# Position bias of the second attention on two engines, and a reordered rounding in the feed-forward

**Trace summary.** How to read it: one execution, slowest core, us unless ns; L and a number is a source line. 1 busy time by engine, 2 the same in 40 slices (tenths; PEclk the granted TensorE clock), 3 DMA queues, 4 the chain that set the end, 5 groups by cost and what they waited for, 6 DMA issues and landing times. The chain is left out here.

```text
span 3911.5 us, 59522 instructions
## 1 busy us (share of the span) xinstructions
PE 3321.3 (85%) x16554; PEld 1774.6 (45%) x16554; DVE 2585.4 (66%) x5778; ACT 2054.3 (53%) x2985; POOL 979.5 (25%) x1116
## 2 busy tenths in 40 slices
PE   3889898888888899998588888888888877799999
PEld 1344444444443576676233333333333333566766
DVE  5456555555553899997366656566666663799997
ACT  2344444444443333332288878888888887233333
POOL 3345444445441222222110110011101100122222
PEclk9789888899897899999688989798899996899999
DMA  3454544544541111111533333333333330111111
GB/s 111 114 139 128 148 124 124 148 124 131 143 112 55 37 47 46 43 48 50 171 100 91 100 87 105 98 87 105 107 91 100 93 100 25 41 47 42 48 46 40
DMA packets 257677, 351.13 MB, mean 90 GB/s; under 512 B 25808, under 2 KB 148560, under 8 KB 257616
## 3 DMA queue, kind: packets, MB, share of 16 engines
q1 hardware_dynamic: 247376, 333.61, 30.3%
q10 hardware_dynamic: 10240, 16.79, 1.7%
HBM read 180.43 MB, written 150.99 MB: 85 GB/s over the span
## 5 line engine op out<-in xcount | busy, mean ns | idle before, releaser
L652 DVE CUSTOM_DVE_ANT_0 b_s_ps<-b_s_ps,b_table 128x512 f32<-128x512 f32 x1024 | 690.2, 716 | 401.2 <-PE b_s_ps L913 383.7
L646 DVE TENSOR_REDUCE a_top<-a_s_ps 128x2 f32<-128x256 f32 (+3 forms) x512 | 422.5, 825 | 341.7 <-PE a_s_ps L922 338.8
L784 ACT ACTIVATE a_probs<-a_st_ps 128x1024 f32<-128x1024 f32 (+3 forms) x512 | 348.2, 700 | 479.2 <-PE a_st_ps L943 457.3
L784 ACT ACTIVATE b_probs<-b_st_ps 128x1024 f32<-128x1024 f32 x512 | 519.7, 1015 | 152.0 <-PE b_st_ps L943 150.4
L773 ACT ACTIVATE b_st_ps<-b_table 128x1024 f32<-128x1024 f32 x512 | 526.3, 1028 | 14.3
L913 PE MATMUL b_s_ps<-b_k_stack,b_q_stack 48*128 48x512 f32 x1024 | 258.9, 502 | 221.4 <-DVE b_top L652 207.9
L1375 PE MATMUL f_down<-wd_t,f_h_t 128*128 128x256 f32 x1536 | 356.3, 382 | 5.9 <-DVE f_x_out L1249 4.2
L1352 PE MATMUL f_gate<-wgu_t,f_z_t 128*128 128x352 f32 x1024 | 350.5, 465 | 3.0 <-ACT f_z_t L1295 3.0
L1145 POOL TENSOR_TENSOR f_h_dq<-f_h_q,f_h_scale 128x704 f32<-128x704 f32 x128 | 177.7, 1388 | 688.4 <-DVE f_h_q L1223 688.4
L1356 PE MATMUL f_up<-wgu_t,f_z_t 128*128 128x352 f32 x1024 | 348.5, 463 | 0.0
L960 PE MATMUL b_o_ps<-b_probs,b_values 128*32 128x512 f32 x2048 | 333.6, 730 | 0.0
(11 more groups left out here) (170 smaller groups left out, 5166.5 us busy)
## 6 DMA issues: line engine op xcount, KB each, us to landing
qk_rows<-a_parts SPq DMA_DIRECT2D x192, 256.0 KB
qk_rows<-b_parts SPq DMA_DIRECT2D x192, 256.0 KB
a_q_stack<-qk_rows SPq DMA_DIRECT2D x128, 192.0 KB
a_k_stack<-qk_rows SPq DMA_DIRECT2D x128, 192.0 KB
b_q_stack<-qk_rows SPq DMA_DIRECT2D x128, 192.0 KB, 3.9
b_k_stack<-qk_rows SPq DMA_DIRECT2D x128, 192.0 KB, 3.9
a_swapped<-a_plain ACTq DMA_DIRECT2D x128, 128.0 KB, 3.8
a_x_in<-in_x SPq DMA_DIRECT2D x16, 512.0 KB, 6.4
```

The costliest lines, as they stand in the source:

```text
L646: dve.tensor_reduce(out=top[:, g, :].rearrange("p (f c) -> p f c", f=2)[:, :, col], in_=s_ps[:, :, 0:keys_of(qt)], op=ALU.max, axis=AX.X)\
L652: ins = dve.tensor_tensor_reduce(out=s_ps[:, f, :], in0=s_ps[:, f, :], in1=table[:, HT * t + 2 * hp + f, P * qt:P * qt + L], scale=1.0, sc ...
L784: act.activation(probs[:, ko % 2, 2 * pr:2 * pr + 2, first:L], st_ps[s % 2][:, :, first:L], ACT.Exp, scale=SCALE if rotary else 1.0).then_ ...
```

**Starting point.**

| | us |
|---|---|
| median of three runs | 3907.89 |
| lowest, highest | 3893.64, 3922.02 |
| profiled execution, its own time | 3913.23 |
| its span in the trace | 3911.5 |

**Reference program.**

```python
# second attention, 16 heads of 16, L1 = L2 = 512
idx = jnp.arange(L1)[:, None] - jnp.arange(L2)[None, :] + (L2 - 1)
attn_mask = pos_bias[:, idx]                      # pos_bias: 16 x 1023
scores = jnp.einsum('bhqd,bhkd->bhqk', q, k) * scale + attn_mask[None]
attn = jax.nn.softmax(scores, axis=-1)
heads = jnp.einsum('bhqk,bhkd->bhqd', attn, v)
...
# feed-forward: x and h are quantised in blocks of 16 to FP4 values before each product
xn = xb / scale
idx = jnp.searchsorted(_MID, jnp.abs(xn))
q = _GRID[idx] * jnp.sign(xn) * scale
...
gate = fp4_linear(x, w_gate)
y = fp4_linear(x, w_up)
h = jax.nn.silu(gate) * y
return fp4_linear(h, w_down)
```

**Patch.** On even steps the bias no longer comes from ScalarE's copy. It is split into three BF16 parts whose sum is the FP32 value, written to memory, and read back as `hankel`: 32 partitions for each part, each partition shifted by one element. After the turned score (which now starts the accumulation) eight matmuls with a selection matrix `pick` (96 rows, 32 columns: a one in each part's band) add the three parts, 32 output partitions and 512 columns each. ScalarE's copy remains on odd steps. The building of `hankel` happens once, at the start of the second attention. In both feed-forwards VectorE's `z_round` (a difference and a product, 128 x 512 each) stands ahead of `h_add` instead of behind it.

```diff
+HANK = 3 * VW + 3 * P + L
+PE_PAIRS = (0,)
...
+            def load_hankel():
+                src = tables["bias_parts"]
+                sp.wait_ge(bias_split, 5)
+                for part in range(NPART):
+                    sp.dma_start(src[part, :, 0:2 * L - 1],
+                                 probs[0:H, 1, part, :].bitcast(BF16)[:, 0:2 * L - 1]).then_inc(bias_saved, 16)
+                sp.wait_ge(bias_saved, 16 * NPART)
+                for part in range(NPART):
+                    for i, pr in enumerate(PE_PAIRS):
+                        for f in range(2):
+                            sp.dma_start(hankel[VW * part:VW * (part + 1), :, 2 * i + f, :],
+                                         bass.AP(src.tensor, (part * H + 2 * pr + f) * 2 * L,
+                                                 [[1, VW], [G * 2 * L, H // G], [1, HANK]])).then_inc(hankel_loaded, 16)
...
+            def split_bias():
+                dve.wait_ge(bias_loaded, 16)
+                n = 2 * L - 1
+                row, rest = (probs[0:H, 0, 2 * a:2 * a + 2, :].rearrange("h a n -> h (a n)")[:, 0:n] for a in range(2))
+                high, mid, low = (probs[0:H, 1, a, :].bitcast(BF16)[:, 0:n] for a in range(NPART))
+                dve.tensor_copy(high, row).then_inc(bias_split, 1)
...
                     if not rotary:
                         p, n = (b, s + 1) if s < TICKS - 1 else (b + 1, 0)
-                        if ok(p):
+                        if ok(p) and n % 2 not in PE_PAIRS:
                             put_bias(p, n)
...
+                elif s % 2 in PE_PAIRS:
+                    since(pe, exp_done, at(b, TICKS, s - 1))
                 else:
-                    pe.wait_ge(bias_put, at(b, TICKS, s + 1))
+                    pe.wait_ge(bias_put, at(b, TICKS // 2, s // 2 + 1))
+                own = rotary or s % 2 in PE_PAIRS
...
-                                    q_stack[t][rows, hp, first:L], start=rotary, stop=True, skip_group_check=True)
-                ins.then_inc(st_done, 1)
+                                    q_stack[t][rows, hp, first:L], start=own, stop=True, skip_group_check=True)
+                if rotary or s % 2 not in PE_PAIRS:
+                    ins.then_inc(st_done, 1)
+
+            def bias_turned(b, s):
+                t, g, _, kt, _ = turned_unit(s)
+                if isinstance(b, int) and b == 0 and s < 2:
+                    pe.wait_ge(hankel_loaded, 16 * NPART * 2 * len(PE_PAIRS))
+                for f in range(2):
+                    for a in range(NT):
+                        ins = pe.matmul(st_ps[s % 2][VW * a:VW * (a + 1), f, :], pick[:, :],
+                                        hankel[:, 2 * t + g, 2 * PE_PAIRS.index(s % 2) + f,
+                                               VW * a + P * kt:VW * a + P * kt + L],
+                                        start=False, stop=True, tile_position=(0, VW * a), skip_group_check=True)
                 ins.then_inc(st_done, 1)
...
                         score_turned(b, s)
+                        if not rotary and s % 2 in PE_PAIRS:
+                            bias_turned(b, s)
...
                 if c == 0 and has(t, 0, 2 * (pairs - 2)):
                     z_add(i + 1)
+                    z_round(i + 1)
                 if c == 1 and has(t, 1, 2 * (pairs - 3) + 1):
                     z_norm_stats(i + 2)
                 if has(t, 0, NTOK - 1):
                     h_add(t)
-                if c == 0 and has(t, 0, 2 * (pairs - 2)):
-                    z_round(i + 1)
```

More of the change, by code:

```diff
@@ L243, in attention @@
         table = None if rotary else sb("table", [P, H, TAB])
+        hankel = None if rotary else sb("hankel", [NPART * VW, H // G, 2 * len(PE_PAIRS), HANK], BF16)
+        pick = None if rotary else sb("pick", [NPART * VW, VW], BF16)
         x_in, y, x_res = sb("x_in", [P, NT, D]), sb("y", [P, NT, D]) if rotary else None, sb("x_res", [P, NT, D])
@@ L292, in attention @@
             None if rotary else sem(n) for n in ("bias_scaled", "bias_put", "st_begun"))
+        bias_loaded, bias_split, bias_saved, hankel_loaded = (
+            None if rotary else sem(n) for n in ("bias_loaded", "bias_split", "bias_saved", "hankel_loaded"))
         selected = sem("selected") if rotary else None
@@ L303, in attention @@
         item_copied = item_biased if rotary else qk_ready
-        n_set = 9 if rotary else 6
+        n_set = 9 if rotary else 7 + NPART
         n_const = 16 * (len(w) + len(vecs) + (4 if rotary else 2))
@@ L420, in _ @@
             load_x(0)
+            if not rotary:
+                sp.dma_start(probs[0:H, 0, 0:2, :].rearrange("h a n -> h (a n)")[:, 0:2 * L - 1], tables["bias"])\
+                    .then_inc(bias_loaded, 16)
             for dst, src in loads:
@@ L449, in body @@
                     if not rotary and only(b, -1):
+                        load_hankel()
                         load_table(1)
@@ L496, in _ @@
             else:
-                pool.wait_ge(set_up, 5)
+                pool.memset(pick[:, :], 0.0).then_inc(set_up, 1)
+                pool.wait_ge(set_up, 6)
+                for part in range(NPART):
+                    own = pick[VW * part:VW * (part + 1), :]
+                    pool.affine_select(out=own, in_=own, compare_op=ALU.not_equal, fill=1.0, base=0,
+                                       pattern=[[-1, VW]], channel_multiplier=1).then_inc(set_up, 1)
+                    pool.wait_ge(set_up, 7 + part)
             pool.memset(values[:, :, :, DH:DH + 1], 1.0).then_inc(set_up, 1)
@@ L587, in _ @@
         def _(dve):
+            def split_bias():
[4 more added lines that the diff above has]
+                dve.tensor_copy(high, row).then_inc(bias_split, 1)
+                dve.wait_ge(bias_split, 1)
+                dve.tensor_tensor(rest, row, high, ALU.subtract).then_inc(bias_split, 1)
+                dve.wait_ge(bias_split, 2)
+                dve.tensor_copy(mid, rest).then_inc(bias_split, 1)
+                dve.wait_ge(bias_split, 3)
+                dve.tensor_tensor(row, rest, mid, ALU.subtract).then_inc(bias_split, 1)
+                dve.wait_ge(bias_split, 4)
+                dve.tensor_copy(low, row).then_inc(bias_split, 1)
             def statistics(p, k, t):
@@ L684, in _ @@
             dve.wait_ge(set_up, n_set)
+            if not rotary:
+                split_bias()
             def body(b):
@@ L1398, in build @@
     scratch = [nc.dram_tensor(f"qk_rows{i}", (HT // 2, 2, 3, DH, L), FP32, kind="Internal").ap() for i in range(4)]
+    bias_parts = nc.dram_tensor("bias_parts", (NPART, H, 2 * L), BF16, kind="Internal").ap()
     with ExitStack() as ctx:
@@ L1411, in build @@
                   {k: io["b_" + k] for k in ("bq", "bk")},
-                  {"bv": io["b_bv"], "bo": io["b_bo"], "bias": io["b_bias"]})
+                  {"bv": io["b_bv"], "bo": io["b_bo"], "bias": io["b_bias"], "bias_parts": bias_parts})
         feed_forward(nc, "f2", x3, io["out"], ident, wgu_t, wd_t)
```

**Effect.** Change in run time: +4.8%.

The changed kernel takes 4086.44 us (median of 4 runs, 4069.16 to 4126.47), the kernel before 3904.61 us: a ratio of 1.0476 (of the means) with a 95% interval of 1.038 to 1.0572. It is slower by 182 us, outside the range that was forecast. The profiled execution took 4069.16 us, its span in the trace is 4067.5 us.

What follows compares the result with a forecast made beforehand. The prediction took the second attention's loop of TensorE and VectorE through one score buffer as the bound, not ScalarE. It summed 3908 + 110 (matmuls) - 40 (clock) + 5 (set-up) - 13 (feed-forward) to 3970 us, predicting 3965, range 3875 to 4045.

Steps and rivals of the forecast that it cites:

- ScalarE, the busiest engine of the second attention, is not what the others wait for, so its relief brings nothing: Second attention: ScalarE mostly waits for TensorE, so the 1.03 us copies leaving it on even steps count for nothing.
- The matmuls go into the interval between the turned and the plain scores of an even step, which has 0.23 us to spare or nothing: Second attention, TensorE: this interval already holds the 1.0 us weighted sum; 0.23 us is spare, nothing where a job stands.
- They take about 0.5 us: Second attention, TensorE: eight BF16 matmuls per even step take about half the weighted sum's 1.06 us.
- in place of 110: Second attention: added matmul time, 11 x 0.5 + 5 x 0.27, is 6.9 us an item, 110 us over 16.
- A denser TensorE recovers about half of what the low clock costs, 40 us: Second attention: low-clock stretches follow TensorE's waits and cost some 5 us an item; about half, 40 us, may come back.
- The strongest way to the other side: Second attention: extra matmuls overlap to about 0.3 us, TensorE's clock stays high, about 3860 us; faster by over 1%: 0.20.
- The set-up costs 5 us: Start of the second attention: building the shifted copies adds about 5 us.
- the feed-forward's reordering gives back 13: Feed-forward: the wait for ScalarE's square is filled; 64 pairs of tiles at about 0.2 us give back 13 us.
- 5 us an item: Second attention: stretches at the low clock, following TensorE's waits, cost some 5 us an item.

**Why the prediction was wrong.**

The changed kernel is slower for one main reason: eight bias matmuls stand on even steps ahead of the plain scores, where TensorE has no time to spare. The second attention grew by 181 us, from 1368 to 1549: about 140 us for the new matmuls at the high clock, and 57 because TensorE's clock fell, less 16 of idle time. With the matmuls left out the whole kernel took 3901 us, as before; with the same matmuls moved behind the scores, into TensorE's wait for VectorE, it took 3819. The forecast of 3970 us had the place of the cost right, but it counted on a clock that rises.

Point by point:

- *ScalarE, the busiest engine of the second attention, is not what the others wait for, so its relief brings nothing.* Right. Taking a 1.03 us copy off each even step and putting nothing in its place left the second attention at 1366 us, against 1368. The sign to read was that ScalarE, 84% busy there, waited 150 us for TensorE's turned scores, while TensorE waited 193 us for VectorE and 13 for ScalarE's copies.
- *The matmuls go into the interval between the turned and the plain scores of an even step, which has 0.23 us to spare or nothing.* Right: TensorE's idle time fell by 16 us in all, and the 5 of a batch item's 16 intervals that hold no job (a projection, transpose or output product), with 0.23 us each, make 18 over 16 items.
- *They take about 0.5 us.* Nearly right. At the high clock TensorE's next matmul starts 0.54 us behind the first of a group. For 256 groups this makes about 140 us, less the 16 of idle time that they fill 124, in place of 110.
- *A denser TensorE recovers about half of what the low clock costs, 40 us.* This is the step that failed. The granted clock fell, from 0.87 to 0.85. Of the 197 us that TensorE's busy time grew, about 140 are the new work at the high clock, and 57 are slower execution of old and new. 40 us forecast as a gain came as a loss of 57, with a scatter of some 10 us: in the three traces without these matmuls the same work took TensorE 1105, 1115 and 1121 us. The engine became denser where it was dense, between the odd and the even scores. The wait for VectorE ahead of the odd scores stayed, at up to 1.5 us, and in the trace the clock goes from 2.4 to 1.2 GHz behind such waits: the weighted sum then takes 1.93 us in place of 1.06. The second attention has 116 stretches of more than 1 us without a matmul before and 145 after; with the waits filled it has 35, and with the matmuls behind the scores 15, at granted clocks of 0.87, 0.85, 0.95 and 0.98. That the idle waits, and not the work added, cost the clock was shown by filling them with more work: 12 matmuls that add zero, in seven of these waits of an item, raised the clock to 0.95 and brought the changed kernel from 4086 to 3947 us. The Trainium skill, page "TensorE: Matmul & The Clock Gate", section "A second HAM failure mode: psum-queue depth-cycling", describes a kernel in which TensorE "micro-idles between MM groups frequently enough" that its clock swings between two levels; this trace agrees, with 1.42 us waits and group times of 0.61 and 1.05 us.
- *The strongest way to the other side: the matmuls overlap to 0.3 us and keep the clock high nearly throughout, 3860 us.* By the prediction's own terms this comes to 3878. Neither happened in the changed kernel. The second half did happen with the matmuls behind the scores (0.98, 3819 us), at much the same 0.55 us a group: not by a shorter group, but by its place.
- *The set-up costs 5 us, and the feed-forward's reordering gives back 13.* About right. From the start of the last matmul that transposes the second attention's weights to its first turned scores it is 74 us, against 72 before, and each feed-forward is 6 to 7 us shorter. The reordering alone measured 0.9938 of the kernel before (0.9911 to 0.9965).

With the terms as measured, 124 for the matmuls, 57 for the clock, 2 for the set-up and -13, the sum is 170 us; the medians differ by 182. Without the clock's 57 us it would be 113, or 4021 us, inside the range that was forecast (3875 to 4045).

One thing stays open: what exactly makes the clock fall behind some waits and not behind others. Waits of 1.4 us are followed by either level in the traces, and no run varied the waits' length or spacing. The two kernels whose clock rose, with the waits filled and with the matmuls behind the scores, also leave TensorE idle for less of the second attention (11 to 12%, against 18% before and 15% after the change), and no run tells the two apart.

**What to carry to other kernels.**

When work is moved to an engine that waits in each round, find the side of the wait on which the new instructions will stand: ahead of the instruction that others wait for they cost their full time, behind it they fill the wait. The same matmuls cost 4.8% in one place and gave 2.6% one place later. And where TensorE waits briefly but often, work in those waits can pay for itself by the clock. In this kernel work added elsewhere did not: TensorE's busy share rose from 82 to 85%, and its clock fell from 0.87 to 0.85.

**What the runs showed of the hardware that was not expected.**

- Work that computes nothing made the kernel faster. In the changed kernel, 1344 matmuls with a stationary matrix of zeros, 95 us of TensorE's time, raised the granted clock of the second attention from 0.85 to 0.95 and shortened the kernel from 4086 to 3947 us. The Trainium skill, page "TensorE: Matmul & The Clock Gate", section "What's actually happening", says that "the default state is throttled, and activity releases the throttle"; this run agrees, though all that its added matmuls do is to add zero.
- A granted clock of 0.87 is costly. The second attention's instructions without the bias matmuls took TensorE 1115 us in the kernel before, and about 1142 - 140 = 1002 us when the clock was 0.98: some 113 us of the kernel before were low clock, 7 us an item, though TensorE was busy 82% of that time. The prediction had put it at 5 us an item.
- Eight BF16 matmuls of 96 rows, 32 columns and 512 elements each, some 390 ns apiece in the trace at the high clock, end 0.61 us after the first begins, so most of each runs beside the others. The next instruction starts after 0.54 us.
